# FFN attention context kept with features on partitions: softmax sums moved by DMA, one reciprocal, one GpSimd product

## The diff under test

The values get a layout in which heads 0 to 3 have their context in rows 0 to 15 of a group of 32 and their sums in rows 16 to 31, and heads 4 to 7 the other way round. Four DMAs move the sums of each half opposite the context rows in one tile `sums`; four more put the context rows of the second half into `mixed[0]`. One reciprocal of 128x512 on VectorE and one product of 128x512 on GpSimd make the context with features on partitions, in an order of features that the rows of Wo now follow. The twelve transposes of a step, two small reciprocals, two products and the copy of the turned context are gone. The diff leaves out the declarations of semaphores:

```diff
--- before.py
+++ after.py
@@ -44,6 +44,11 @@
...
+V_GROUP = 4 * 2 * DH + DH
@@ -175,6 +182,10 @@
             sp.dma_start(be_rows[:, :], be).then_inc(loaded, 16)
             sp.dma_start(ew_t[:, :], ew.rearrange("c n -> (c n)").partition_broadcast(P)).then_inc(loaded, 16)
             sp.dma_start(aw_t[:, :], act_w.partition_broadcast(P)).then_inc(loaded, 16)
+            for h in range(H):
+                first = 32 * (h % 4) + DH * (h // 4)
+                sp.dma_start(wo_rows[first:first + DH, :, :], Wo[:, h * DH:(h + 1) * DH, :].rearrange("c i k -> i c k"))\
+                    .then_inc(wo_loaded, 16)
 
             sp.wait_ge(scaled, 5 * CELLS)
             sp.wait_ge(qk_bias_ready, 2)
@@ -257,7 +269,7 @@
 
             for c in range(CELLS):
                 scale(c, C_NODE, we[:, edges[c][0], :], ew_t[:, 3 * c:3 * c + 1]).then_inc(scaled, 1)
-                scale(c, C_NODE + P, w4[:, 3, c, :], aw_t[:, c:c + 1]).then_inc(scaled, 1)
+                scale(c, C_NODE + P, wo_rows[:, c, :], aw_t[:, c:c + 1]).then_inc(scaled, 1)
                 e = edges[c][0]
                 i = dve.tensor_tensor(out=bq[:, c:c + 1], in0=be_cols[:, e:e + 1], in1=ew_t[:, 3 * c:3 * c + 1],
                                       op=ALU.mult)
@@ -318,7 +330,7 @@
         k_parts = [sb(f"k_parts{p}", [P, 3, S], BF16) for p in range(2)]
         q_rest = sb("q_rest", [P, S])
         k_rest = sb("k_rest", [P, S])
-        values = [sb(f"values{p}", [P, CH, H, 2 * DH]) for p in range(2)]
+        values = [sb(f"values{p}", [P, CH * 2 * V_GROUP]) for p in range(2)]
         v_source = [sb(f"v_source{p}", [P, S]) for p in range(2)]
         probs = [sb(f"probs{g}", [P, 4, CH, S]) for g in range(2)]
         neg_max = [sb(f"neg_max{u}", [P, 8]) for u in range(2)]
@@ -326,8 +338,8 @@
         neg_parts = [sb(f"neg_parts{u}", [P, 3, 8], BF16) for u in range(2)]
         neg_rows = [sb(f"neg_rows{u}", [24, P], BF16) for u in range(2)]
         mixed = [sb(f"mixed{g}", [P, S]) for g in range(2)]
-        inv_sum = sb("inv_sum", [P, 2, CH, 4])
-        ctx_tok = sb("ctx_tok", [P, CH, H, DH])
+        sums = sb("sums", [P, S])
+        inv_sums = sb("inv_sums", [P, S])
         ctx_feat = sb("ctx_feat", [P, S])
         w_v = [sb(f"w_v{p}", [P, P]) for p in range(2)]
         w_node = [sb(f"w_node{p}", [P, 2 * P + 1]) for p in range(2)]
@@ -500,26 +513,12 @@
                                        w_v[step.par][:, :], start=True, stop=True)
                     mm.then_inc(v_product, 1)
                     to_work((v_ready, step, t, 1, 1))
-                if j in (1, 2) and runs(t, -2):
-                    claim_work()
-                    wait(pe, mixed_ready, before, tb, 2, j)
-                    for c in range(CH):
-                        mm = pe.transpose(work_bank[:, c * P:(c + 1) * P], mixed[j - 1][:, c * P:(c + 1) * P],
-                                          ident[:, :])
-                    mm.then_inc(mix_turned, 1)
-                    to_work((ctx_done, before, tb, 2, j))
-                if j == 3 and runs(t, -2):
-                    claim_work()
-                    for c in range(CH):
-                        mm = pe.transpose(work_bank[:, c * P:(c + 1) * P],
-                                          ctx_tok[:, c, :, :].rearrange("p h d -> p (h d)"), ident[:, :])
-                    mm.then_inc(ctx_turned, 1)
-                    to_work((ctx_ready, before, tb, 1, 1))
                 if j == 4 and runs(t, -2):
                     claim_work()
                     wait(pe, wn_loaded[step.par], before, tb, 16, 16, Step.half_count)
                     wn = w_node[step.par]
                     pe.matmul(work_bank[:, :], wn[:, 0:P], nodes[:, before.node(q_slot), :], start=True, stop=False)
+                    wait(pe, ctx_ready, before, tb, 1, 1)
                     pe.matmul(work_bank[:, :], wn[:, P:2 * P], ctx_feat[:, :], start=False, stop=True)\
                         .then_inc(node_product, 1)
                     to_work((node_ready, before, tb, 1, 1))
@@ -575,7 +574,8 @@
                     wait(pe, v_ready, st, tt, 1, 1)
                 wait(pe, exp_done, st, tt, 32, 16 * g + 12 + c + 1)
                 for h in range(4):
-                    mm = pe.matmul(mix_bank[32 * h:32 * h + 32, :], values[st.par][:, c, 4 * g + h, :],
+                    first = c * 2 * V_GROUP + (4 * g + h) * 2 * DH
+                    mm = pe.matmul(mix_bank[32 * h:32 * h + 32, :], values[st.par][:, first:first + 2 * DH],
                                    probs[g][:, h, c, :], start=(c == 0), stop=(c == CH - 1))
                 mm.then_inc(mix_done, 1)
 
@@ -644,7 +644,11 @@
                 else:
                     return
                 wait(act, mix_done, st, tt, 8, 4 * g + 4)
-                wait(act, mix_turned, st, tt, 2, g - 1)
+                if g == 0:
+                    wait(act, ctx_ready, st, tt, 1, 0)
+                else:
+                    wait(act, sums_placed[1], st, tt, 64, 0)
+                    wait(act, mixed_joined, st, tt, 64, 0)
                 act.activation(mixed[g][:, :], mix_bank[:, :], ACT.Copy).then_inc(mixed_ready, 1)
 
             def neg_copy(step, t, j):
@@ -662,13 +666,10 @@
                 if j == 0 and runs(t, 0):
                     wait(act, v_product, step, t, 1, 1)
                     wait(act, mix_done, step, t, 8, -8)
-                    act.activation(values[step.par][:, :, :, 0:DH],
-                                   work_bank[:, :].rearrange("p (c h d) -> p c h d", c=CH, h=H),
+                    act.activation(values[step.par][:, :].rearrange("p (n x) -> p n x", x=V_GROUP)[:, :, 0:4 * 2 * DH]
+                                   .rearrange("p n (h y) -> p n h y", h=4)[:, :, :, 0:DH],
+                                   work_bank[:, :].rearrange("p (n h d) -> p n h d", n=2 * CH, h=4),
                                    ACT.Copy).then_inc(v_ready, 1)
-                if j == 3 and runs(t, -2):
-                    wait(act, ctx_turned, before, tb, 1, 1)
-                    wait(act, node_product, before, tb, 1, 0)
-                    act.activation(ctx_feat[:, :], work_bank[:, :], ACT.Copy).then_inc(ctx_ready, 1)
                 if j == 4 and runs(t, -2):
                     wait(act, node_product, before, tb, 1, 1)
                     act.activation(nodes[:, before.node(out_slot), :], work_bank[:, :], ACT.Identity,
@@ -735,16 +736,11 @@
             def work(step, t, j):
                 before, after = step.at(-2), step.at(2)
                 tb, ta = (None if t is None else t - 2), (None if t is None else t + 2)
-                if j in (1, 2) and runs(t, -2):
-                    g = j - 1
-                    turned = work_bank[:, :].rearrange("p (c h n) -> p c h n", c=CH, h=4)
-                    wait(dve, mix_turned, before, tb, 2, g + 1)
-                    dve.reciprocal(inv_sum[:, g, :, :], turned[:, :, :, DH]).then_inc(inv_done, 1)
-                    wait(dve, inv_done, before, tb, 2, g + 1)
-                    wait(dve, ctx_turned, before, tb, 1, 0)
-                    dve.tensor_tensor(out=ctx_tok[:, :, 4 * g:4 * g + 4, :], in0=turned[:, :, :, 0:DH],
-                                      in1=inv_sum[:, g, :, :].unsqueeze(3).broadcast_to([P, CH, 4, DH]),
-                                      op=ALU.mult).then_inc(ctx_done, 1)
+                if j == 2 and runs(t, -2):
+                    for g in range(2):
+                        wait(dve, sums_placed[g], before, tb, 64, 64)
+                    wait(dve, ctx_ready, before, tb, 1, 0)
+                    dve.reciprocal(inv_sums[:, :], sums[:, :]).then_inc(inv_done, 1)
                 for jj, product, parts, rest, hi, left, mid, lo, col in (
                         (5, k_product, k_parts, k_rest, k_hi, k_left, k_mid, k_lo, 2 * P),
                         (6, q_product, q_parts, q_rest, q_hi, q_left, q_mid, q_lo, 2 * P + 1)):
@@ -796,7 +792,7 @@
                 inputs(1)
                 for p in range(2):
                     dve.memset(keys[p][SCORE_ROWS:SHIFT_ROWS, :, :], 1.0)
-                    dve.memset(values[p][:, :, :, DH:], 1.0).then_inc(ones_ready, 1)
+                    dve.memset(values[p][:, :], 1.0).then_inc(ones_ready, 1)
 
                 dve.wait_ge(const_loaded, 32)
                 dve.tensor_scalar(gain[:, :], gain[:, :], 0.5, None, ALU.mult)
@@ -868,6 +864,13 @@
             def body(step, t, between=None):
                 for j in range(8):
                     split_max(step, t, j)
+                    if j == 2 and runs(t, -2):
+                        before, tb = step.at(-2), None if t is None else t - 2
+                        wait(pool, inv_done, before, tb, 1, 1)
+                        wait(pool, mixed_joined, before, tb, 64, 64)
+                        wait(pool, node_product, before, tb, 1, 0)
+                        pool.tensor_tensor(out=ctx_feat[:, :], in0=mixed[0][:, :], in1=inv_sums[:, :], op=ALU.mult)\
```

(29 more changed lines are left out.)

## The program it belongs to

```python
for c in range(6):
    q = ew[c, 0] * (nodes[in_q] @ We[eq] + be[eq])
    k = ew[c, 1] * (nodes[in_k] @ We[ek] + be[ek])
    v = ew[c, 2] * (nodes[in_v] @ We[ev] + be[ev])
    # per head: ctx = softmax(q Wq (k Wk)^T / sqrt(16)) (v Wv)
    o = _mha(q, k, v, Wq[c], Wk[c], Wv[c], Wo[c])
    nodes[c] = act_w[c] * o + q
x = x + 0.5 * layernorm(nodes[5])
```

## The kernel as it stood

| | |
|---|---|
| time, median of 3 runs | 4095.98 us (4095.42 to 4099.89) |
| profiled execution: span | 4097.8 us |
| busy: PE / DVE / ACT / POOL | 94% / 74% / 64% / 24% |
| granted TensorE clock, most slices | 0.9 or more |
| L507 PE transposes of the mix, x768 | 117.1 us busy |
| L514 PE transposes of the context, x384 | 57.8 us busy |
| L742 DVE reciprocals, x192 | 47.5 us busy |
| L745 DVE products, x192 | 81.4 us busy |
| L731 DVE maxima, x1920 | 1852.7 us busy, idle before them 691.3 us |
| L671 ACT copy of the turned context | 0.60 us for one |
| L893 POOL, 128x512, for one | 1.16 us |

### Profiler output for the unedited kernel

How to read it: one execution, slowest core, us unless ns; L and a number is a source line. 1 busy time by engine, 2 the same in 40 slices (tenths; PEclk the granted TensorE clock), 3 DMA queues, 4 the chain that set the end, 5 groups by cost and what they waited for, 6 DMA issues and landing times. The chain is left out here.

```text
span 4097.8 us, 78407 instructions
## 1 busy us (share of the span) xinstructions
PE 3862.7 (94%) x20775; PEld 1625.2 (40%) x20775; DVE 3026.0 (74%) x4844; ACT 2642.6 (64%) x5756; POOL 968.0 (24%) x2108
## 2 busy tenths in 40 slices
PE   3999999999999994999999997799999999999996
PEld 2333333333333332666666664233333333333332
DVE  4777777777777775888888886777777777777775
ACT  1777677777777763555555554577777777777774
POOL 1222222332222211212122221222222232222221
PEclk6999999999999997999999998899999999999998
DMA  3112112221121122111111111212112122121121
GB/s 94 64 63 66 61 64 64 64 67 63 62 66 60 64 74 71 43 44 44 42 46 41 44 44 47 67 62 66 62 62 66 61 68 66 61 66 62 61 66 54
DMA packets 304729, 246.84 MB, mean 60 GB/s; under 512 B 61642, under 2 KB 285406, under 8 KB 304606
## 3 DMA queue, kind: packets, MB, share of 16 engines
q1 hardware_dynamic: 304606, 245.36, 19.8%
HBM read 49.98 MB, written 8.27 MB: 14 GB/s over the span
## 5 line engine op out<-in xcount | busy, mean ns | idle before, releaser
L731 DVE TENSOR_REDUCE ffn_neg_max<-ffn_score 128x2 f32<-128x1024 f32 (+1 forms) x1920 | 1852.7, 1007 | 691.3 <-PE ffn_score L549 675.7
L636 ACT ACTIVATE ffn_probs<-ffn_shifted 128x512 f32<-128x512 f32 x3072 | 1669.0, 596 | 545.4 <-PE ffn_shifted L564 541.5
L564 PE MATMUL ffn_shifted<-ffn_queries,ffn_keys 99*128 99x512 bf16 x3072 | 1176.2, 383 | 10.5 <-DMA ffn_queries<-ffn_neg_rows 4.7
L549 PE MATMUL ffn_score<-ffn_keys,ffn_queries 96*128 96x512 bf16 x3072 | 1178.1, 385 | 6.2 <-DVE ffn_neg_max L731 6.1
L578 PE MATMUL ffn_mix<-ffn_probs,ffn_values 128*32 128x512 f32 x6144 | 817.9, 605 | 0.0
L549 PEld LDWEIGHTS ffn_score<-ffn_keys,ffn_queries 96*128 96x128 bf16 x3072 | 300.4, 98 | 853.6 <-DVE ffn_neg_max L731 451.3
L847 POOL TENSOR_TENSOR ffn_neg_parts<-ffn_neg_max,ffn_zero 128x8 bf16<-128x8 f32 x384 | 76.7, 200 | 1811.1 <-DVE ffn_neg_max L731 1811.1
L564 PEld LDWEIGHTS ffn_shifted<-ffn_queries,ffn_keys 99*128 99x128 bf16 x3072 | 298.5, 97 | 423.4 <-ACT ffn_probs L636 257.7
L1369 ACT ACTIVATE a_probs<-a_score,a_neg_max 128x128 f32<-128x128 f32 (+3 forms) x512 | 264.6, 526 | 221.2 <-DVE a_neg_max L1472 221.2
L1250 PE MATMUL a_score<-a_k_rot,a_q_rot 128*128 128x128 f32 (+3 forms) x1024 | 346.7, 454 | 7.7 <-DVE a_k_rot L1465 7.0
L1472 DVE TENSOR_REDUCE a_neg_max<-a_score 128x1 f32<-128x128 f32 (+3 forms) x512 | 220.8, 481 | 61.2 <-PE a_score L1252 60.4
(11 more groups left out here) (148 smaller groups left out, 4140.5 us busy)
## 6 DMA issues: line engine op xcount, KB each, us to landing
ffn_keys<-ffn_k_parts SPq DMA_DIRECT2D x1152, 64.0 KB, 2.6
ffn_queries<-ffn_q_parts SPq DMA_DIRECT2D x1152, 64.0 KB, 2.6
a_q_swap<-a_q_raw SPq DMA_DIRECT2D x256, 64.0 KB, 2.0
a_k_swap<-a_k_raw SPq DMA_DIRECT2D x256, 64.0 KB, 2.0
ffn_w_qk<-folded_weights SPq DMA_DIRECT2D x96, 129.0 KB, 2.1
ffn_w_node<-folded_weights SPq DMA_DIRECT2D x96, 128.5 KB, 2.3
ffn_w_v<-folded_weights SPq DMA_DIRECT2D x96, 64.0 KB, 1.9
ffn_queries<-ffn_neg_rows SPq DMA_DIRECT2D x384, 6.0 KB
```

Of the source, the lines that this page charges most:

```text
L549: mm = pe.matmul(score_bank[i], q[0:SCORE_ROWS, j, i * P:(i + 1) * P], k[0:SCORE_ROWS, j, :], start=True, stop=True)
L564: pe.matmul(shifted_bank[i % 2][:, :], k[:, h, i * P:(i + 1) * P], q[:, h, :], start=True, stop=True).then_inc(shifted_ready, 1)
L636: act.activation(probs[g][:, h % 4, i, :], shifted_bank[i % 2][:, :], ACT.Exp).then_inc(exp_done, 1)
L731: dve.tensor_reduce(neg_max[u % 2][:, col + n:col + n + width], score_pair[p][:, n * S:(n + width) * S].rearrange("p (c k) -> p c k", c=wi ...
```

## Measured

Slower: a run takes 7.4% more time than it did.

The changed kernel takes 4399.7 us (4396.1 to 4406.3) against 4097.2 us before: ratio 1.074, 95% interval 1.072 to 1.075, or 303 us more. The profiled execution has a span of 4401.1 us.

What follows compares the result with a forecast made beforehand. TensorE was taken to set the FFN stage's pace over 96 steps. Heads 2 to 4 lose 1.1 us, head 1 gives back 0.2: 0.9 a step, 86 us on top of 4097.2, forecast 4180 us, range 4100 to 4260.

Steps and rivals of the forecast that it cites:

- The removed transposes give 0.8 us a step: FFN steps, heads 1 to 3: twelve transposes removed, recorded at 175 us, give 0.8 us a step, 77 us in all.
- The reciprocal takes 3.4 us: VectorE, between the maxima of heads 2 and 3: the 128x512 reciprocal, at 6.6 ns per element, takes an estimated 3.4 us.
- The reciprocal makes slots 2 to 4 lose 1.1 us: FFN heads 2 to 4: late maxima hold head 4's third score product; 1.1 us lost, 0.9 a step after head 1's gain.
- The DMAs in SyncE's queue may delay the rows of maxima a little; nothing is added: SyncE's queue: twelve more small DMAs per step may delay the rows of maxima a little; counted as nothing.
- The other side: VectorE's large reciprocal: at about 1 ns per element the 77 us stay a gain, time 4019 us; faster given 0.18.

## Looking back

### Why the prediction was wrong, point by point

Forecast was 4180 us (4100 to 4260), slower; measured were 4399.7 us against 4097.2, slower by 303. The direction was right and the loss was 3.6 times the forecast 84, so the terms of the sum were wrong.

**The main cause** is that slot 4 of the FFN steps is held up for two reasons at once, each sufficient alone. The 3.34 us reciprocal stands in VectorE's program order ahead of the maxima of slot 3, which slot 4's score products and the turning of the maxima wait for; and eight DMAs stand in SyncE's queue ahead of the rows of maxima that slot 4's shifted products read. Without either, the kernel took 4039 us; with the reciprocal alone 4353, with the DMAs alone 4394, with both 4400. The sum had 163 us for the reciprocal, nothing for the DMAs and 77 us for the removed transposes; measured were 314 for the reciprocal, 46 more for the DMAs on top of it, and 59 for the rest of the change. Taken the other way round the DMAs cost 355 and the reciprocal 5 on top of them, which is within the spread of the runs. Slot 4 grew from 5.10 to 8.88 us, all other slots together shrank by 0.7.

- *The removed transposes give 0.8 us a step, not the 1.8 of their records.* Right in the main. The slots that had them shrank by 0.69 us together, and the kernel with both new costs taken out was 59 us faster than before, where 77 were forecast. A slot without transposes still takes 3.10 us.
- *The reciprocal takes 3.4 us.* Right: 3.34 measured, from two small reciprocals of 248 and 169 ns. That is 6.5 ns per element, where a copy of the same tile took 418 ns, 0.8 per element. The Trainium skill, page "VectorE: DVE Perf Modes", section "First, the fixed hardware budget", says that a reciprocal is an iterated divide with a repeat count of 8. The ratio of the two measured times is 8.0, which goes with it, but no run here shows that the repeat count is the reason.
- *The reciprocal makes slots 2 to 4 lose 1.1 us.* This term was mis-sized. Together with the 0.8 us of the transposes it meant 163 us for the reciprocal (86 + 77); alone it cost 314. Two parts were missing. The chain behind the late maxima was cut off at the score banks. Up to there it held: in the kernel with the reciprocal alone the third score product of slot 4 started 8.9 us after slot 2 began, where 9.1 was forecast. But the turning of the maxima stands ahead of the third shifted product, and needs GpSimd's split of these same late maxima (score at 531.07, split done at 532.17, turn at 532.23), and the last shifted product came after 10.8 us instead of 9.8. The clock is the other part, told below.
- *The DMAs in SyncE's queue may delay the rows of maxima a little; nothing is added.* This step failed too: a term put at nothing that is worth 355 us alone. Each of these DMAs takes about 0.6 us to issue, eight of them stand ahead of one row transfer that has a deadline, and its issue moved from the early part of slot 2 to the start of slot 4 (1.5 us after the first mix product of slot 3). With a copy in the place of the reciprocal the DMAs alone made the kernel 355 us slower than without them; with the rows moved ahead in the queue this fell to 110. The timeline of before showed that six placements took 3.77 us to issue, 0.63 each, and that the rows went 5.1 us ahead of their first reader, so a sum was possible: eight more DMAs take 5.0 us, an estimate, and nothing is left for the rows to land in, which took about 2 us (issued at 732.75, read at 734.83 in the kernel after).
- *Not in the prediction: the granted clock.* In most slots 4, after TensorE's waits, the clock falls from 1.00 to 0.50 (2.4 to 1.2 GHz) for about 3 us, just over the two f32 products of the node: 68 of 92 slots have it and take 9.5 us, the other 24 take 7.4. Ten products without use, put into the idle time, made the kernel 96 us faster (4303.8), and brought the clock of the FFN stages from 0.94 back to 0.97 and 1.00. So about 100 of the 303 us are clock. The Trainium skill, page "TensorE: Matmul & The Clock Gate", section "HAM oscillation — how this bites in real kernels", describes the like: waits for a DMA within a loop let the clock fall in every turn, and the next work starts at half rate. The trace agrees in kind, but one of the two waits here is for VectorE's maxima, and the clock falls in 68 of 92 slots.
- *The other side, a reciprocal at 1 ns per element, 4019 us.* It did not happen. With a copy instead, and without the DMAs, the kernel took 4039 us, so that sum was about right; but with the copy and the DMAs it took 4394, so a fast reciprocal alone would not have brought it.

What stays open: how much of the clock's cost belongs to which wait, why the clock does not fall in 24 of the 92 slots, and what a reciprocal split into pieces between the maxima would give; none was tried.

### What to carry to other kernels

Before work is moved off the busiest engine, take each in-order queue that receives it, DMA issue included, and ask which later item in that queue has a deadline: here one 3.3 us instruction and 5 us of DMA issue each delayed small items that the busiest engine needed within two slots. Follow the delayed result to its last reader, through every engine, and not only to the first wait. Idle time on TensorE costs more than its length where the granted clock falls after it.

### What the runs showed of the hardware

- Issuing a DMA of 16 rows of 2 KB (32 KB) from SyncE's queue takes 0.6 us (four in 2.45 us), a weight load of 128 rows (129 KB) 0.35 to 0.39 us. So the issue time did not go by the bytes, and it filled the queue while the 16 DMA engines were busy 22% of the span.
- In the kernel after, in 68 of 92 slots 4, the granted clock fell to half; in the one shown by stretches it did so after two waits, 1.34 and 1.13 us, with one score product between them, and came back about 3 us later.
- A reciprocal of 128x512 f32 takes 3343 ns on VectorE, a copy of the same tile 418 ns.
- Adding 920 products that nobody reads made a kernel 96 us faster.
